# A two-layer graph-attention and mixture-of-experts kernel: two small operations of the first attention change engines, one of the second is issued later

## The chip, the cores and the metric

The kernel runs on one core of a Trainium2 chip. The metric is the device time of one execution in microseconds (us). The core has TensorE (PE; its weight loads are listed apart as PEld), VectorE (DVE), ScalarE (ACT), GpSimd (POOL) and SyncE (SP, which only issues transfers here). Each runs its own instructions in order, and they wait for one another through semaphores.

## The reference, cut to what matters

Input x holds 128 graphs of 128 nodes with 128 features. Every step adds its result to x:

```
x = x + elu(softmax(where(adj, leaky(s1_i + s2_j), -9e15)) @ h)      h = layernorm(x) @ W    one head
x = x + sum over the top 2 of 8 experts of weight * (relu(xn @ W1 + b1) @ W2 + b2)
x = x + the same attention with 4 heads of 32 columns
x = x + the same experts with gelu and softmax weights over all 8 experts
```

A layer normalisation needs the inverse deviation (variance + 1e-5)^(-1/2) of every row. elu(v) is v where v > 0 and exp(v) - 1 elsewhere.

## The kernel before, in words

All of x lies in on-chip memory (X: 128 partitions, 128 graphs, 133 columns: 128 features, then mean, inverse deviation, two expert weights and the row's number). The program has four stages, twice two: the first attention (l = 0), its experts, the second attention (l = 1), its experts. The expert stages start when all rows have been scattered to memory, sorted by pair of experts.

An attention works on quartets of four graphs, 32 of them, as a software pipeline: in step t each engine does a different phase for a different quartet. `attention_steps` runs the steps, and `step` in each engine's block is a list, written by hand, that fixes the order of that engine. One step of the first attention holds one unit of scores (128x512), one step of the second holds four.

What a step of the first attention holds, as far as it matters here:

- VectorE: the inverse of the row sums, the negated maxima of the scores (`maxima`), the weighted average (`weigh`), the two statistics of a quartet (`row_stats`, `row_moments`), `add_eps` (L916: variance plus 1e-5), `leaky`, the elu (`elu`, L969: min(ex, 1) max hp into mn), the residual (`residual`, L977: X + mn - 1), and the choice of experts. That choice is a chain of small instructions, each of which waits for the one before it by a semaphore. It works on two quartets at once: `first` and `second` in odd steps, `weights` and `place` in even ones. `place(t, 4)` (L1092) writes the row indices.
- GpSimd: `deviations` (L408: (variance + eps) to the power -0.5), then four indirect DMAs (L454) that scatter 128 rows each. Those of an even step wait for the row indices.
- ScalarE: copies from the PSUM banks, relu, the exponentials (L758), the elu's exponential (L774, ex), and the scaling of rows by the inverse deviation (L781), which waits for `rstd`.
- TensorE: transposes (the second ones of X wait for `resid_done`), projections, scores, the mixing (L594), logits and the ranks (L631, L633) within an expert pair.

In the second attention the residual is already added by GpSimd (`add_elu`, L423), the rows are scaled by GpSimd (L416), and GpSimd splits the summands of the scores (L430 to L438). negm, the negated maximum of the rectified scores, is written by `negated_leaky_max` (L933) at the end of each unit, and read by the exponentials of that unit, which ScalarE runs a unit later.

Of the kernel before, what the change touches and what calls it, by code (L numbers as in the profile page):

```python
# [30 lines left out]
ALU = mybir.AluOpType  # L31
ACT = mybir.ActivationFunctionType
AX_X = mybir.AxisListType.X

P = 128
QG = 4
# [16 lines left out]
def build_program(nc, x, adj, gnn_w, gnn_a, gate_w, gate_b, w1, b1, w2, b2, consts, out):  # L53
# [20 lines left out]
    with ExitStack() as ctx:  # L74
# [34 lines left out]
        minus_one = sb("minus_one", [P, 1])  # L109
        xn = two("xn", [P, QG, P])  # L110
# [82 lines left out]
        stats_done, moments, eps_added, rstd = sem("stats_done"), sem("moments"), sem("eps_added"), sem("rstd")  # L193
        xn_ready, means_done, centred_done = sem("xn_ready"), sem("means_done"), sem("centred_done")
# [174 lines left out]
        def _(pool):  # L369
# [12 lines left out]
            pool.memset(minus_one[:, :], -1.0)  # L382
            pool.memset(pc[:, :], 0.0)
# [18 lines left out]
            def deviations(l, t):  # L402
# [4 lines left out]
                pool.wait_ge(eps_added, n)  # L407
# [11 lines left out]
            def add_elu(q):  # L419

                rows = X[:, QG * q:QG * q + QG, 0:P]
                pool.wait_ge(elu_done, NQ + q + 1)
# [17 lines left out]
            for l in range(2):  # L440
                for t in range(-1, NQ + 8 + 2 * l):
                    if l and 0 <= t - 6 < NQ:
                        add_elu(t - 6)
# [4 lines left out]
                    if of_step(l, t):  # L448
                        deviations(l, t)
# [263 lines left out]
        def _(act):  # L713
            act.preload_act_table_set("exp_and_others")
# [10 lines left out]
            for l in range(2):  # L725
# [58 lines left out]

                def copy_x2T(t):
# [11 lines left out]
                def step(t, j, B):  # L797
                    if l == 0:
# [5 lines left out]
                        copy_h(t, j)  # L804
                        copy_x2T(t)
                        exps(t, j, 0)
# [17 lines left out]

                attention_steps(act, step, 7 + 2 * l)
# [20 lines left out]
                if l == 0:  # L846
                    act.preload_act_table_set("exp_and_others")

        @block.vector
        def _(dve):  # L850
# [29 lines left out]
            for l in range(2):  # L880
# [46 lines left out]
                def negated_leaky_max(t, j, u0):  # L927
                    q, ph, u, n, exists = unit(l, t, j, u0, None)
# [32 lines left out]
                def elu(t, j):  # L961
# [5 lines left out]
                    if l:  # L967
                        wait(dve, resid_done, NQ + t - 5)
                    dve.scalar_tensor_tensor(mn[k][:, :], ex[k][:, :], 1.0, hp[k][:, :], ALU.min,  # L969
                                             ALU.max).then_inc(elu_done, 1)  # L970

                def residual(t, j):

                    if not there(t, 4, NQ):
                        return
                    dve.wait_ge(elu_done, t - 3)
                    dve.scalar_tensor_tensor(xcols(t - 4, 0, P), mn[j % 2][:, :].rearrange("p (g d) -> p g d", g=QG),  # L977
                                             -1.0, xcols(t - 4, 0, P), ALU.add, ALU.add).then_inc(resid_done, 1)
# [116 lines left out]
                def step(t, j, B):  # L1095
                    if l == 0:
# [15 lines left out]
                        add_eps(t)  # L1112
# [3 lines left out]
                        weights(t, 1)  # L1116
# [11 lines left out]
                        for n in range(2, SECOND_LINKS):  # L1128
                            second(t, n)
# [169 lines left out]
```

## Time and profile before

| | us |
|---|---|
| median of three runs | 1409.2 (1408.48 to 1413.47) |
| the profiled execution | 1412.19 |
| its span, first to last instruction | 1410.4 |
| busy: PE, DVE, ACT, POOL | 1236.2, 1221.6, 1007.7, 852.1 |

The first attention takes about the first 300 us, its experts about 310 to 625, the second attention about 635 to 1100, counting its drain, and the last experts the rest. Busy time counts an instruction from its recorded start to its end. On VectorE and ScalarE the next instruction often starts some 0.08 us before the one before it has ended, so what an instruction costs in a full engine is the distance between two starts.

### The profile page before, as it was taken

To read this page: it belongs to the slowest core of one execution; us is meant where nothing else is said; L and a number is where in the kernel's file an instruction comes from. 1 tells how busy PE (TensorE), PEld (TensorE's weight loads), DVE (VectorE), ACT (ScalarE), POOL (GpSimd) and SP (SyncE) were. 2 spreads that over 40 slices of the span, in tenths; PEclk is the share of its full clock that TensorE was granted. 3 is DMA by queue.
4 is the path that set the end of the run, shared out by engine and by line. 5 is a ranking of instruction groups with operands and counts; after the bars stand their busy time and mean duration, and the time that the engine had idled before them with its cause. 6 is when DMAs were issued, how large, how long until landed. Compare 5 with 4: busy or idle time off the path is not lost. (4 is left out here: it accounts for less than half of the span.)

```text
span 1410.4 us, 37919 instructions
## 1 busy us (share of the span) xinstructions
PE 1236.2 (88%) x10370; PEld 1142.4 (81%) x10418; DVE 1221.6 (87%) x4845; ACT 1007.7 (71%) x3609; POOL 852.1 (60%) x865
## 2 busy tenths in 40 slices
PE   4988889717999999977999999999983699999997
PEld 4777778617999999975777888878882699999997
DVE  3899999948999999976789999999875599999997
ACT  3877777504667676656999999999970466676665
POOL 2267777775555555545447878787656355555554
PEclk9999999857999999998999999999965799999999
DMA  7811111111222222228100000000001122222221
GB/s 189 187 33 38 34 36 36 40 48 38 74 66 70 67 73 68 65 55 245 42 2 25 25 21 23 23 25 25 21 24 37 50 68 68 69 72 68 71 71 34
DMA packets 114412, 82.08 MB, mean 58 GB/s; under 512 B 23239, under 2 KB 105691, under 8 KB 114208
## 3 DMA queue, kind: packets, MB, share of 16 engines
q1 hardware_dynamic: 96096, 45.38, 12.9%
q0 software_dynamic: 18112, 34.27, 7.0%
q8 instruction: 92, 1.51, 0.5%
q14 instruction: 112, 0.92, 0.2%
HBM read 43.44 MB, written 39.66 MB: 59 GB/s over the span
## 5 line engine op out<-in xcount | busy, mean ns | idle before, releaser
L841 ACT ACTIVATE hh<-bank,wst 128x128 f32<-128x128 f32 x1240 | 354.7, 369 | 184.5 <-PE bank L694 184.5
L694 PE MATMUL bank<-xsT,wst 128*128 128x128 f32 x2480 | 331.5, 277 | 0.0
L706 PE MATMUL bank<-experts,hh 128*128 x2480 | 329.4, 276 | 1.1 <-ACT hh L841 1.1
L454 POOL DMA_INDIRECT rows_by_pair<-X,idx_rows x256 | 252.3, 985 | 113.0 <-issue 67.0
L694 PEld LDWEIGHTS bank<-xsT,wst 128*128 128x128 f32 x2480 | 305.2, 194 | 0.0
L706 PEld LDWEIGHTS bank<-experts,hh 128*128 128x128 f32 x2480 | 303.5, 193 | 1.5 <-issue 1.5
L758 ACT ACTIVATE ps<-es,negm 128x128 f32<-128x128 f32 x640 | 251.9, 421 | 11.1 <-DVE es L942 11.1
L476 POOL DMA_INDIRECT out_dram<-yo,xs x155 | 160.7, 1037 | 145.6 <-issue 80.8
L476 POOL DMA_INDIRECT between_blocks<-yo,xs x155 | 162.5, 1048 | 138.2 <-DVE yo L1250 72.0
L408 POOL TENSOR_TENSOR X<-X,neghalf 128x8 f32<-128x8 f32 (+1 forms) x77 | 118.4, 1537 | 123.0 <-DVE X L916 122.3
L594 PE MATMUL bank<-hsb,pT 128*128 128x32 f32 (+1 forms) x1280 | 177.9, 285 | 0.8 <-ACT pT L768 0.8
L594 PEld LDWEIGHTS bank<-hsb,pT 128*128 128x128 f32 x1280 | 166.4, 203 | 2.8 <-issue 1.6
L1230 DVE COPY wst<-experts 128x258 f32 x620 | 155.8, 294 | 0.4
L1227 DVE TENSOR_SCALAR xsn<-xs 128x128 f32<-128x128 f32 x310 | 110.9, 358 | 51.0 <-DMA xs<-rows_by_pair 31.9
L758 ACT ACTIVATION_READ_ACCUMULATOR ps<-es,negm 128x1 f32 x640 | 140.8, 220 | 0.0
L835 ACT ACTIVATE xsT<-bank 128x128 f32<-128x128 f32 x310 | 91.1, 294 | 63.3 <-PE bank L688 63.3
L924 DVE TENSOR_REDUCE nmx<-bank 128x4 f32<-128x512 f32 x160 | 108.5, 678 | 22.2 <-PE bank L555 12.8
L1242 DVE SCALAR_TENSOR_TENSOR ya<-bank,xs,xb 128x128 f32<-128x128 f32 x310 | 107.6, 347 | 21.1 <-PE bank L706 6.3
L688 PE MATMUL bank<-ident,xsn 128*128 128x128 f32 x310 | 86.1, 278 | 44.5 <-DVE xsn L1227 44.4
L893 DVE BATCH_NORM_STATS2 st<-X 128x6 f32<-128x128 f32 x512 | 110.4, 277 | 15.8 <-POOL X L423 9.9
L942 DVE SCALAR_TENSOR_TENSOR es<-bank,rel 128x512 f32<-128x512 f32 x160 | 108.2, 676 | 17.8 <-ACT rel L750 17.6
L575 PE MATMUL bank<-ident,ps 128*128 128x128 f32 x640 | 103.3, 285 | 20.4 <-ACT pT L768 12.2
(142 smaller groups left out, 2317.1 us busy)
## 6 DMA issues: line engine op xcount, KB each, us to landing
xs<-rows_by_pair SPq DMA_DIRECT2D x310, 66.5 KB
X<-in_x_dram SPq DMA_DIRECT2D x32, 256.0 KB, 3.9
X<-between_blocks SPq DMA_DIRECT2D x32, 256.0 KB, 3.8
experts<-in_L_ffn_W_dram SPq DMA_DIRECT2D x32, 128.0 KB, 2.5
rows_by_pair<-X,idx_rows POOLq DMA_INDIRECT x256
between_blocks<-yo,xs POOLq DMA_INDIRECT x155
out_dram<-yo,xs POOLq DMA_INDIRECT x155
rows_by_pair<-no_row SPq DMA_DIRECT2D x1, 1862.0 KB, 14.4
```

Source lines behind the costliest of these rows:

```text
L408: pool.tensor_tensor(var, var, neghalf[:, 0:len(groups), :], ALU.pow).then_inc(rstd, 1)
L454: pool.indirect_dma_start(rows_dram, bass.IndirectOffsetOnAxis(ap=idx_rows[l][:, n:n + 1], axis=0), X[:, n, :], None).then_inc(scattered, 16)
L476: pool.indirect_dma_start(result, bass.IndirectOffsetOnAxis(ap=xs[j][:, ROW - 1:ROW].bitcast(U32), axis=0), yo[j % 4][:, :], None, bounds_ ...
L594: mm = pe.matmul(O_[ph % 2][:, c], p_i, hsb[ph][:, c], start=True, stop=True)
L694: mm = pe.matmul(HH_[k][:, c * P:(c + 1) * P], wst[k][:, c // 2, (c % 2) * P:(c % 2 + 1) * P], xsT[k % 2][:, :], start=True, stop=True)
L706: mm = pe.matmul(y, hh[k % 2][:, 2 * e + c, :], w2_c.rearrange("p a d -> p (a d)"), start=(c == 0), stop=(c == 1))
L758: ins = act.activation(ps[k][:, i * P:(i + 1) * P], es[k][:, i * P:(i + 1) * P], ACT.Exp, bias=negm[ph if l == 0 else u][:, i:i + 1], accu ...
L841: ins = act.activation(hh[k % 2][:, c, :], HH_[k][:, c * P:(c + 1) * P], func, bias=wst[k][:, c // 2, HID + c % 2:HID + c % 2 + 1])
L893: ins = dve.bn_stats(st[t % RQ][:, i, g, :], graph(q, g, 0, P))
L924: dve.tensor_reduce(nmx[k][:, :], E_[k][:, :].rearrange("p (b c) -> p b c", b=4), AX_X, ALU.max, negate=True).then_inc(max_done, 1)
L1227: dve.tensor_scalar(xsn[j % 4][:, :], xs[j][:, 0:P], xs[j][:, P:P + 1], xs[j][:, P + 1:P + 2], ALU.subtract, ALU.mult).then_inc(xsn_done, 1)
L1230: copied = dve.tensor_copy(wst[j % 4][:, e, :], experts[:, bass.ds(pair[e], 1), 0:SECOND].rearrange("p a c -> p (a c)"))
```

## The change

Four edits. (1) In the first attention ScalarE computes the inverse deviation as exp(-0.5 * ln(variance + eps)), with two activations; VectorE's `add_eps` and GpSimd's power are gone there. The activation table that holds both functions is loaded once at the start. (2) In the first attention GpSimd adds mn to X with `add_elu`, and VectorE's `residual` is gone. The -1 of the elu is no longer subtracted in X; it is taken from the experts' b2 instead (-2.0 in place of -1.0). (3) VectorE's hand-written order in the first attention: `weights(t, 2)` comes behind the elu, and the last two links of `second` move into the next step. (4) In the second attention `negated_leaky_max` is issued just ahead of the next unit's `leaky`, no longer at its own unit's end.

```diff
@@ GpSimd @@
-            def add_elu(q):
+            def add_elu(l, q):
                 rows = X[:, QG * q:QG * q + QG, 0:P]
-                pool.wait_ge(elu_done, NQ + q + 1)
+                pool.wait_ge(elu_done, l * NQ + q + 1)
                 pool.tensor_tensor(rows, rows, mn[q % 2][:, :].rearrange("p (g d) -> p g d", g=QG),
                                    ALU.add).then_inc(resid_done, 1)
...
-                    if l and 0 <= t - 6 < NQ:
-                        add_elu(t - 6)
+                    q = t - 4 - 2 * l
+                    if 0 <= q < NQ:
+                        add_elu(l, q)
...
-                    if of_step(l, t):
+                    if l and of_step(l, t):
                         deviations(l, t)
@@ ScalarE @@
-            act.preload_act_table_set("exp_and_others")
+            act.preload_act_table_set("natural_log_exp_and_others")
...
+                def log_of_variance(t):
+                    groups = of_step(l, t)
+                    if l == 0 and groups:
+                        var = moment(groups, P + 1, P + 2)
+                        act.wait_ge(moments, t + 2)
+                        act.activation(var, var, ACT.Ln, bias=eps_col[:, :]).then_inc(logged, 1)
+
+                def inverse_deviation(t):
+                    groups = of_step(l, t)
+                    if l == 0 and groups:
+                        var = moment(groups, P + 1, P + 2)
+                        act.wait_ge(logged, t + 2)
+                        act.activation(var, var, ACT.Exp, scale=-0.5).then_inc(rstd, 1)
...
                         copy_h(t, j)
+                        log_of_variance(t)
                         copy_x2T(t)
+                        inverse_deviation(t)
                         exps(t, j, 0)
                         scale_rows(t)
@@ VectorE, first attention @@
-                        add_eps(t)
...
                         weights(t, 1)
+                        second(t - 1, 5)
                         leaky(t, j, 0)
                         first(t, 6)
+                        second(t - 1, 6)
                         place(t, 3)
-                        weights(t, 2)
                         first(t, 7)
                         elu(t, j)
+                        weights(t, 2)
                         second(t, 0)
+                        second(t, 1)
                         weights(t, 3)
-                        second(t, 1)
-                        residual(t, j)
+                        for n in range(2, 5):
+                            second(t, n)
                         place(t, 4)
-                        for n in range(2, SECOND_LINKS):
-                            second(t, n)
@@ VectorE, second attention @@
+                            negated_leaky_max(t, j, u)
                             leaky(t, j, u)
...
                                 place(t, 4)
-                            negated_leaky_max(t, j, u)
@@ VectorE, experts' b2 @@
-                    V.tensor_scalar(b2_all[:, :, :], b2_all[:, :, :], -1.0, None, ALU.add).then_inc(b2_less, 1)
+                    V.tensor_scalar(b2_all[:, :, :], b2_all[:, :, :], -2.0, None, ALU.add).then_inc(b2_less, 1)
```

Three places of the order. On VectorE in the first attention, before, an odd step from the elu on and then the end of the even step that follows (eq, c, code, pc, is_first, num are small tiles of the choice of experts; mn is the elu):

```order
L969 SCALAR_TENSOR_TENSOR mn<-ex,hp 128x512
L1028 TENSOR_TENSOR eq<-l,lm 128x64
L1030 TENSOR_TENSOR eq<-eq,cst 128x64
L977 SCALAR_TENSOR_TENSOR X<-mn,X 128x4x128
L1032 TENSOR_REDUCE c<-eq 128x8
...
L1088 TENSOR_REDUCE slotf<-slm 128x8
L1061 TENSOR_TENSOR num<-is_first,EX 128x16
L969 SCALAR_TENSOR_TENSOR mn<-ex,hp 128x512
L1064 TENSOR_TENSOR X<-num,den 128x8x2
L977 SCALAR_TENSOR_TENSOR X<-mn,X 128x4x128
L1092 TENSOR_SCALAR idx_rows<-slotf 128x8
```

The same two places of VectorE in the changed kernel (L988 is its elu, L1103 its row indices):

```order
L988 SCALAR_TENSOR_TENSOR mn<-ex,hp 128x512
L1039 TENSOR_TENSOR eq<-l,lm 128x64
L1041 TENSOR_TENSOR eq<-eq,cst 128x64
L1043 TENSOR_REDUCE c<-eq 128x8
...
L1052 TENSOR_TENSOR is_first<-c 128x8
L1099 TENSOR_REDUCE slotf<-slm 128x8
L988 SCALAR_TENSOR_TENSOR mn<-ex,hp 128x512
L1072 TENSOR_TENSOR num<-is_first,EX 128x16
L1075 TENSOR_TENSOR X<-num,den 128x8x2
L1103 TENSOR_SCALAR idx_rows<-slotf 128x8
```

The wide residual is gone from both, two dependent small instructions with two inputs each stand right behind the elu, and the second is_first has moved from the odd step's end into the even step.

On GpSimd in the first attention, before, two steps:

```order
L408 TENSOR_TENSOR X<-X,neghalf 128x2x4
L454 DMA rows_by_pair<-X,idx_rows 462336x133 x4
L408 TENSOR_TENSOR X<-X,neghalf 128x2x4
L454 DMA rows_by_pair<-X,idx_rows 462336x133 x4
```

And in the changed kernel:

```order
L426 TENSOR_TENSOR X<-X,mn 128x4x128
L458 DMA rows_by_pair<-X,idx_rows 462336x133 x4
L426 TENSOR_TENSOR X<-X,mn 128x4x128
L458 DMA rows_by_pair<-X,idx_rows 462336x133 x4
```

The small power of each step has given way to a wide addition, which waits for that step's elu.

On VectorE in the second attention, before, from one unit's weighted average to the next but one unit's maxima (es is the leaky scores, nmx the maxima):

```order
L957 TENSOR_TENSOR hp<-bank,rinv 128x512
L933 SCALAR_TENSOR_TENSOR negm<-nmx 128x4
L1077 TENSOR_TENSOR slm<-bank,base 128x224
L1081 TENSOR_TENSOR base<-base,bank 128x28
L942 SCALAR_TENSOR_TENSOR es<-bank,rel 128x512
```

And in the changed kernel, a unit later in the same step:

```order
L936 TENSOR_SCALAR X<-X 128x2x4
L953 SCALAR_TENSOR_TENSOR negm<-nmx 128x4
L962 SCALAR_TENSOR_TENSOR es<-bank,rel 128x512
```

negm has moved from behind the unit's other work to the instruction ahead of es.

## Rows read from the trace of the kernel before

**Rows 1.** Windows of 50 us, one per attention: length, then busy time by engine.
```profile
150.00:200.00 50.00, 44.86 (x324) 39.05 (x322) 47.60 (x228) 38.75 (x121) 36.18 (x31) 0.93 0.10 34
850.00:900.00 50.00, 47.08 (x428) 40.37 (x433) 48.71 (x180) 49.36 (x182) 39.90 (x45) 1.00 0.07 23
```

**Rows 2.** Timeline of VectorE, an odd step: start, duration, engine, line, operation.
```profile
200.04 0.17 DVE L1092 TENSOR_SCALAR idx_rows<-slotf 128x8 uint32<-128x8 f32 x1
...
205.72 0.68 DVE L969 SCALAR_TENSOR_TENSOR mn<-ex,hp 128x512 f32<-128x512 f32 x1
206.32 0.22 DVE L1028 TENSOR_TENSOR eq<-l,lm 128x64 f32<-128x64 f32 x1
206.58 0.23 DVE L1030 TENSOR_TENSOR eq<-eq,cst 128x64 f32<-128x64 f32 x1
206.72 0.69 DVE L977 SCALAR_TENSOR_TENSOR X<-mn,X 128x512 f32<-128x512 f32 x1
207.32 0.21 DVE L1032 TENSOR_REDUCE c<-eq 128x8 f32<-128x64 f32 x1
...
208.20 0.23 DVE L1039 TENSOR_TENSOR is_first<-c 128x8 f32<-128x8 f32 x1
...
208.55 0.17 DVE L949 RECIPROCAL rinv<-rowsum 128x4 f32<-128x4 f32 x1
```

**Rows 3.** Timeline of VectorE, the even step that follows.
```profile
213.03 0.17 DVE L916 TENSOR_SCALAR X<-X 128x8 f32<-128x8 f32 x1
...
214.46 0.68 DVE L969 SCALAR_TENSOR_TENSOR mn<-ex,hp 128x512 f32<-128x512 f32 x1
215.06 0.17 DVE L1064 TENSOR_TENSOR X<-num,den 128x16 f32<-128x16 f32 x1
215.18 0.69 DVE L977 SCALAR_TENSOR_TENSOR X<-mn,X 128x512 f32<-128x512 f32 x1
215.79 0.16 DVE L1092 TENSOR_SCALAR idx_rows<-slotf 128x8 uint32<-128x8 f32 x1
```

**Rows 4.** Timeline of GpSimd, the same two steps.
```profile
205.84 2.10 POOL L408 TENSOR_TENSOR X<-X,neghalf 128x8 f32<-128x8 f32 x1
...
213.29 1.75 POOL L408 TENSOR_TENSOR X<-X,neghalf 128x8 f32<-128x8 f32 x1 [0.24 <-DVE X L916]
216.75 1.03 POOL L454 DMA_INDIRECT rows_by_pair<-X,idx_rows  x1 [1.71 <-DVE idx_rows L1092]
```

**Rows 5.** Timeline of GpSimd in the second attention, two places.
```profile
727.73 1.40 POOL L423 TENSOR_TENSOR X<-X,mn 128x512 f32<-128x512 f32 x1 [1.22 <-DVE mn L969]
...
858.68 1.20 POOL L423 TENSOR_TENSOR X<-X,mn 128x512 f32<-128x512 f32 x1
```

**Rows 6.** Timeline of VectorE at the same two places.
```profile
726.89 0.69 DVE L969 SCALAR_TENSOR_TENSOR mn<-ex,hp 128x512 f32<-128x512 f32 x1 [0.68 <-ACT ex L774]
...
727.70 0.39 DVE L1036 TENSOR_TENSOR pc<-cst,code 128x224 bf16<-128x224 f32 x1
728.12 1.03 DVE L1039 TENSOR_TENSOR is_first<-c 128x8 f32<-128x8 f32 x1
...
858.79 1.12 DVE L933 SCALAR_TENSOR_TENSOR negm<-nmx 128x4 f32<-128x4 f32 x1
```

**Rows 7.** Group of L933, us 100 to 280: count, busy us, mean ns.
```profile
L933 DVE SCALAR_TENSOR_TENSOR negm<-nmx 128x4 f32<-128x4 f32 x21 | 3.2, 153 | 0.0
```

**Rows 8.** Group of ScalarE, us 100 to 280.
```profile
L795 ACT ACTIVATE EX<-lm 128x72 f32<-128x72 f32 x12 | 3.2, 263 | 1.5 <-DVE lm L1016 1.5
```

**Rows 9.** Waits, us 100 to 280: who waited for whom, us, times, longest.
```profile
ACT ps L758 <- DVE es L942: 8.6, 13, 1.0
```

**Rows 10.** Waits, us 750 to 950.
```profile
ACT rel L750 <- DVE nmx L924: 1.9, 9, 0.2
```

**Rows 11.** Timeline of GpSimd, end of the first attention.
```profile
248.97 1.03 POOL L454 DMA_INDIRECT rows_by_pair<-X,idx_rows  x1 [1.70 <-DVE idx_rows L1092]
...
310.50 0.95 POOL L454 DMA_INDIRECT rows_by_pair<-X,idx_rows  x1 [0.30 <-issue]
```

More of the change, by code:

```diff
@@ L109, in build_program @@
         minus_one = sb("minus_one", [P, 1])
+        eps_col = sb("eps_col", [P, 1])
         xn = two("xn", [P, QG, P])
@@ L193, in build_program @@
         stats_done, moments, eps_added, rstd = sem("stats_done"), sem("moments"), sem("eps_added"), sem("rstd")
+        logged = sem("logged")
         xn_ready, means_done, centred_done = sem("xn_ready"), sem("means_done"), sem("centred_done")
@@ L382, in _ @@
             pool.memset(minus_one[:, :], -1.0)
+            pool.memset(eps_col[:, :], EPS)
             pool.memset(pc[:, :], 0.0)
@@ L406, in deviations @@
                 var = moment(groups, P + 1, P + 2)
-                pool.wait_ge(eps_added, n)
+                pool.wait_ge(eps_added, t + 2)
                 pool.tensor_tensor(var, var, neghalf[:, 0:len(groups), :], ALU.pow).then_inc(rstd, 1)
@@ L823, in step @@
                                 copy_h(t, j)
+                log_of_variance(-1)
+                inverse_deviation(-1)
                 attention_steps(act, step, 7 + 2 * l)
@@ L845, in _ @@
                 tile_steps(act, tile, 1)
-                if l == 0:
-                    act.preload_act_table_set("exp_and_others")
         @block.vector
@@ L927, in negated_leaky_max @@
                 def negated_leaky_max(t, j, u0):
-                    q, ph, u, n, exists = unit(l, t, j, u0, None)
+                    q, ph, u, n, exists = unit(l, t, j, u0, "leaky")
                     if not exists:
@@ L966, in elu @@
                     dve.wait_ge(ex_done, l * NQ + t - 3)
-                    if l:
-                        wait(dve, resid_done, NQ + t - 5)
+                    wait(dve, resid_done, l * NQ + t - 5)
                     dve.scalar_tensor_tensor(mn[k][:, :], ex[k][:, :], 1.0, hp[k][:, :], ALU.min,
                                              ALU.max).then_inc(elu_done, 1)
[L972 to L978, printed above, removed]
                 def take_logits(t):
@@ L1185, in _ @@
                 row_moments(-1)
-                add_eps(-1)
+                if l:
+                    add_eps(-1)
                 attention_steps(dve, step, 7 + 2 * l)
```

## The prediction
> **What bounds the kernel now.** I read the windows by stage first. In the first attention VectorE is busy 47.60 of 50 us, TensorE 44.86 at a granted clock of 0.93, ScalarE only 38.75; in the second ScalarE is busy 49.36 and VectorE 48.71 [rows 1]. So a step of the first attention lasts as long as VectorE's list, and what counts there is the distance between starts on VectorE. The second attention is close to ScalarE's own length, and VectorE's savings count only where ScalarE waits for it. Then two steps instruction by instruction, an odd one (first half of the choice of experts) and the even one behind it [rows 2, 3], with GpSimd beside them [rows 4]. From row indices to row indices (200.04 to 215.79) a pair lasts 15.75 us. I count 12 pairs in this state, steps 7 to 30, until GpSimd's last wait for indices at 248.97; from there it issues transfer after transfer until 310.50 [rows 11], and the experts can't start before the last one.
>
> **What VectorE saves.** Odd step: the residual L977 stands between L1030 and L1032. L1030 ends at 206.81, and a dependent small instruction starts 0.04 us behind the end of its predecessor (L1028 ends 206.54, L1030 starts 206.58), so L1032 could start at 206.85 in place of 207.32: 0.47 us. The two is_first, from 208.20, leave this step. pc ended 0.04 us before them, at 208.16, and an independent successor starts about 0.08 before an end, so L949 would start at 208.08 in place of 208.55: 0.47 us. add_eps lies in a gap of the chain here: 0.1 us at most. Sum 1.0 us [rows 2].
>
> Even step: the residual costs 215.18 to 215.79, 0.61 us, and add_eps 0.2 us (0.17 and its wait) [rows 3]. Against that two is_first come in, 0.1 us each between independent instructions; and with num behind the elu, X (L1064) has to wait for num and the row indices for X, each 0.04 behind an end instead of 0.08 ahead of it: 0.12 us twice. Sum 0.81 - 0.2 - 0.24 = 0.4 us. Pair: **-1.4 us** before any contention.
>
> **What the addition on GpSimd costs VectorE.** The second attention has this addition already, L423. At 858.68 it runs until 859.88; VectorE's negm, 128x4 and with both inputs in SBUF, starts at 858.79 and ends at 859.91 [rows 5, 6], 1.12 us where its length is 153 ns [rows 7]. So a two-input instruction that comes second is held until the addition has ended.
>
> The place at 727.73 tells who comes first. The elu ends at 727.58, and the addition, which waited for it, starts 0.15 us later. pc (two inputs) has started at 727.70, 0.03 us before the addition: it lasts its normal 0.39, and the addition is the one prolonged, 1.40 in place of 1.20. The next two-input instruction, at 728.12, takes 1.03 us instead of 0.23 or less [rows 2, 5, 6]. So 0.03 us ahead wins, and 0.11 behind (negm) loses.
>
> Now the changed first attention. Odd step: the elu ends at 206.40, so the addition starts at 206.55 and runs to about 207.75. L1028 is through at 206.54; L1030 can't start before 206.58, 0.03 us late. If it loses it ends at about 207.8 in place of 206.81, 1.0 us. If it wins, the addition begins behind it and holds the next two-input one (code, two links on) instead; that costs about 0.6 us (end near 207.88 instead of 207.27). Even step: the elu ends at 215.14, the addition starts at 215.29. num runs 215.06 to 215.23, and X can start at 215.27, 0.02 us ahead. If it wins like pc, it loses nothing, and the next two-input instruction in VectorE's list (lg<-lg,gbias) comes only behind the row indices, rinv, the 0.66 us maxima, lg and the 0.68 us average, some 1.5 us later, with the addition over. If it loses, it ends at 216.52 in place of 215.44, 1.1 us. I take 1.0 in the odd step and 0 in the even one; the ends are 0 (both escape) and 2.1 us (both lose) a pair.
>
> The Trainium skill ("SBUF — State Buffer", Who interferes with whom) has this as a rule: a VectorE instruction with two SBUF inputs and a GpSimd instruction that reads SBUF exclude each other, the first to start keeping the shared ports to its end. For the addition the trace agrees, 1.12 us in place of 0.15. For the power it does not: L408 runs from 205.84 to 207.94, and the two-input instructions at 206.58 and 206.72 last 0.23 and 0.69 us, as they do elsewhere [rows 2, 4]. By the rule the power would cost a hold-up already, which the change would merely exchange; by the rows it costs none, and the one from the addition is new.
>
> Net per pair -1.4 + 1.0 = -0.4 us; 12 pairs: **-5 us**.
>
> **ScalarE's two additions.** Ln and Exp on 128x8 are no longer than the exponential on 128x72, 263 ns [rows 8]: at most 0.53 us a step. ScalarE idles 11 us in 50 [rows 1], and ahead of the exponentials alone 8.6 us in 180 [rows 9], so I take them as hidden in the full steps. Before those, while the pipeline fills and the steps go round through ScalarE and TensorE, they can delay the exponentials by up to 0.3 us in each of three or four steps: **+1 us**. rstd is read a step later and comes sooner than by a power of 1.75 us. Were the cover gone, the price would be 0.5 us in each of 37 steps, 19 us.
>
> **The end of the first attention.** From 249 us GpSimd is the bound: 40 transfers and the powers of the last steps between them [rows 11]. The additions that replace those are of like length (1.2 against 1.0 to 1.5 us), one fewer. But the addition waits for the elu, late in VectorE's step, where the power waited only for the moments; with VectorE's steps at 6 to 7 us and GpSimd's at four times 1.26 plus 1.2, 6.3 us, GpSimd now waits 0.5 us in some of steps 31 to 35. I take **+1 us** (-2 to +5).
>
> **The second attention.** With negm a unit later VectorE does two other instructions while the addition runs, worth 0.4 us in even steps and nothing in odd ones, where another two-input instruction (oh) stands there. Of that the end sees only what ScalarE waits for VectorE: 1.9 us in 200 [rows 10], 3.3 us in 350. I take **-2 us** (-4 to +1). The table load that falls away between the stages lies in a wait.
>
> **Sum.** -5 + 1 + 1 - 2 = -5 us on the profiled execution's 1412.19 (span 1410.4 and 1.8 around it), 1407. The median before is 1409.2, so the same difference gives **1404**.
>
> **Rivals.**
> - *X loses in the even step too.* Its margin is 0.02 us. Then 12 pairs cost 1.1 us more each, and the last steps 1 to 2 us: +14, so 1418, slower than before; the change turns from gain to loss once an average pair loses more than 1.4 us to the addition. For it: the margin is that of one rounding, and at 858.79 the one behind lost everything. Against it: pc won by 0.03. Chance 0.22.
> - *Hardly any hold-up* (L1030 wins and code escapes, or the wide addition gets its ports late). Then nearly 1.4 us for 12 pairs, 17, is gained, ScalarE's and the last steps' terms cancel the second attention's: 1409.2 - 19 = 1390. For it: under the power nothing is held. Against it: three of the addition's rows show it. Chance 0.14.
> - *L1030 wins, code is held.* 0.6 in place of 1.0 a pair, 5 us less: 1399. Chance 0.14.
> - *Log and exponential aren't hidden.* They stand ahead of the exponentials of the scores, and the log waits for moments of the same step. Up to 19 us more, about 1420. Against it: the idle time. Chance 0.06.
>
> **How the numbers follow.** My forecast has 0.44, with 1398 to 1411 as its own range. A measurement can tell about 0.5%, 7 us, from no change, so the bounds are 1402.2 and 1416.2. Of the forecast's 0.44, 0.14 is faster, 0.29 same, 0.01 slower. Of the first rival's 0.22, 0.14 is slower and 0.08 same; the second is faster; of the third 0.10 is faster and 0.04 same; of the fourth 0.05 is slower and 0.01 same. Faster 0.38, same 0.42, slower 0.20. The range leaves out the lower part of the second rival and the upper of the first and fourth: 1389 to 1419.
>
> **What would show it.** In the profile after, on VectorE: in odd steps the second eq behind the elu (0.23 before) at about 1.2 us, ending with GpSimd's addition; in even steps X<-num,den (0.17 before) unchanged, and the addition beside it prolonged. If X is at 1.2 us too, the first rival holds; if code is the long one, the third; if none is, the second. A pair should last about 15.4 us instead of 15.75, and GpSimd's last L454 end 2 to 4 us earlier. ScalarE's exponentials should wait for es about as before. In the second attention the long negm of odd steps should be gone with oh held in its place, and ScalarE's wait for nmx be smaller. The prediction is wrong if pairs get longer, or shorter by more than 1 us.

## The result: slower by 1.0%, and the profile after

The changed kernel took 1425.53 us (median of five runs, 1422.57 to 1429.52), the kernel before 1412.27 us beside it (1408.48 to 1414.81). The ratio is 1.0103, with an interval of 1.0083 to 1.0124. The prediction said 1404 us and a range of 1389 to 1419: the kernel became slower where a gain was forecast, and the time lies above the range. The profiled execution took 1427.75 us, with a span of 1426.0.

Of the page of the changed kernel, the busy times (share of the span, instructions) and the group of the addition (busy us, mean ns, idle time before it):

```profile
PE 1236.5 (87%) x10370; PEld 1142.2 (80%) x10418; DVE 1225.8 (86%) x4775; ACT 1018.7 (71%) x3684; POOL 824.0 (58%) x860
...
L426 POOL TENSOR_TENSOR X<-X,mn 128x512 f32<-128x512 f32 x64 | 76.1, 1189 | 119.5 <-DVE mn L988 118.9
```

VectorE lost 32 wide residuals and the first attention's additions of eps, and yet it is busy 1225.8 us, 4.2 more than the 1221.6 of before. That is the first thing to see: the remaining instructions have become longer. The windows of the changed kernel that answer to [rows 1] (length, busy time of PE, PEld, DVE, ACT, POOL, granted clock, DMA share, GB/s):

```profile
150.00:200.00 50.00, 43.47 (x318) 37.88 (x317) 47.09 (x211) 38.97 (x126) 30.37 (x30) 0.94 0.11 34
850.00:900.00 50.00, 45.43 (x419) 39.07 (x424) 48.31 (x179) 48.34 (x181) 38.41 (x44) 1.00 0.07 24
```

In the first attention VectorE runs 211 instructions where it ran 228, and is almost as busy with them (47.09, before 47.60). ScalarE is hardly fuller (38.97, before 38.75). In the second attention ScalarE has lost 1.0 us of busy time and VectorE 0.4 in the same 50 us: less work got through.

By stage, from the starts of VectorE's maxima and of the last transfers in the two profiled executions, one of each kernel:

| us | before | after | difference | predicted |
|---|---|---|---|---|
| start to the first maxima | 26.6 | 27.3 | +0.7 | } +1 |
| steps 0 to 7, filling | 45.1 | 47.3 | +2.2 | } |
| steps 7 to 29 of the first attention | 176.4 | 181.5 | +5.1 | -5 |
| from there to its last scatter | 62.3 | 61.9 | -0.4 | +1 |
| first experts and into the second attention | 337.1 | 337.1 | 0 | 0 |
| second attention, first to last maxima | 394.9 | 401.0 | +6.1 | -2 |
| its last scatters | 56.7 | 58.5 | +1.8 | 0 |
| last experts | 311.2 | 311.5 | +0.3 | 0 |

The 1.8 us of the last scatters are probably not the change's: two of the runs below that hold all four edits but for one order (num ahead, elu last) have 56.6 there, and the run with log and exponential alone, which has the old second attention, has 58.5. Two stages remain: the first attention, +8 with its filling, and the second, +6. A stage can also differ with no edit in it: in the run with log and exponential alone the second attention took 397.4 us, 2.5 more than before, all of it in the last 7 of its 128 maxima. So for the second attention the length of a pair of steps is the better measure: from maxima to maxima a pair took 25.1 us before and takes 25.6 now, in eight pairs running, which is 4 of the 6.1 us.

**Steps of the first attention, after.** Timeline of VectorE and GpSimd in the changed kernel, an even step and the odd one behind it, which answer to [rows 2, 3] (start, duration, engine, line, operation):

```profile
203.94 0.68 DVE L988 SCALAR_TENSOR_TENSOR mn<-ex,hp 128x512 f32<-128x512 f32 x1
204.71 1.18 POOL L426 TENSOR_TENSOR X<-X,mn 128x512 f32<-128x512 f32 x1 [2.44 <-DVE mn L988]
204.74 1.18 DVE L1075 TENSOR_TENSOR X<-num,den 128x16 f32<-128x16 f32 x1
206.02 0.17 DVE L1103 TENSOR_SCALAR idx_rows<-slotf 128x8 uint32<-128x8 f32 x1
...
211.63 0.68 DVE L988 SCALAR_TENSOR_TENSOR mn<-ex,hp 128x512 f32<-128x512 f32 x1
212.23 0.22 DVE L1039 TENSOR_TENSOR eq<-l,lm 128x64 f32<-128x64 f32 x1
212.40 1.18 POOL L426 TENSOR_TENSOR X<-X,mn 128x512 f32<-128x512 f32 x1 [1.12 <-DVE mn L988]
212.48 1.18 DVE L1041 TENSOR_TENSOR eq<-eq,cst 128x64 f32<-128x64 f32 x1
```

X<-num,den took 0.17 us before and takes 1.18; the second eq took 0.23 and takes 1.18. Both are held in every step from 7 to 34. What the prediction got wrong is in the second row: the elu ends at 204.62, and the addition starts at 204.71, 0.09 us behind it, where the prediction had read 0.15 from the second attention. X then starts 0.03 us behind the addition, not 0.02 ahead of it. The square bracket at 204.71 says that GpSimd had been waiting 2.44 us for this elu: it is not short of time, so its addition starts as soon as the elu releases it.

Why 0.09 us here and 0.15 in the other place? The trace shows one thing that differs. Where the addition stands directly behind GpSimd's power, it has two semaphores to wait for, that of the power and that of the elu. There the wait for the elu is an instruction of its own, and the addition starts 0.14 to 0.15 us behind the elu. Where the power is gone, or transfers stand between, the addition carries the wait for the elu itself. In the changed kernel the separate one occurs only at the start of the second attention:

```profile
L425 POOLq EVENT_SEMAPHORE  x5: 17/17/17, 686.5 to 734.8; - x5
```

In those five places the addition starts 0.14 us behind the elu, and 0.08 to 0.09 in the 31 others where it starts on the elu's release. The kernel before has the same five, and 727.73, at which the prediction read its 0.15, is one of them. (With the power left in the first attention, in the run with the addition alone below, there are 37 such instructions, and 0.14 to 0.15 us wherever the power is over in time.) So by removing the power the change itself brought the addition 0.06 us forward.

**The second attention, after.** Waits of the changed kernel over 750 to 950 us, which answer to [rows 10] (us in total, times, longest):

```profile
ACT rel L754 <- DVE nmx L944: 6.7, 16, 0.5
```

ScalarE waited 1.9 us there before [rows 10]. The timeline of VectorE and GpSimd in an odd step shows what VectorE loses:

```profile
855.70 1.92 DVE L1023 TENSOR_TENSOR oh<-eq,c 128x64 f32<-128x64 f32 x1
856.34 1.19 POOL L426 TENSOR_TENSOR X<-X,mn 128x512 f32<-128x512 f32 x1
...
858.18 0.43 POOL L435 TENSOR_TENSOR low<-sumsT,high 128x128 f32<-128x128 f32 x1
858.23 0.47 DVE L1025 SCALAR_TENSOR_TENSOR l<-oh,lm 128x64 f32<-128x64 f32 x1
...
859.40 0.43 POOL L441 TENSOR_TENSOR partsT<-low,middle 128x128 bf16<-128x128 f32 x1
859.46 0.45 DVE L1039 TENSOR_TENSOR eq<-l,lm 128x64 f32<-128x64 f32 x1
```

The same place in the kernel before, VectorE and GpSimd:

```profile
846.51 1.70 DVE L933 SCALAR_TENSOR_TENSOR negm<-nmx 128x4 f32<-128x4 f32 x1
846.98 1.20 POOL L423 TENSOR_TENSOR X<-X,mn 128x512 f32<-128x512 f32 x1
...
848.88 0.21 DVE L1014 SCALAR_TENSOR_TENSOR l<-oh,lm 128x64 f32<-128x64 f32 x1
848.91 0.46 POOL L432 TENSOR_TENSOR low<-sumsT,high 128x128 f32<-128x128 f32 x1
```

As predicted, oh is held in place of negm. Not predicted: everything behind it has slid against GpSimd's list, and two more links of the chain now start 0.05 and 0.06 us behind a two-input instruction of GpSimd and last 0.47 and 0.45 us instead of 0.21 and 0.23. In the kernel before, l started 0.03 us ahead of `low` and got through. Both held instructions, oh and the old negm, begin well ahead of the addition's recorded start, by 0.64 and 0.47 us: the rule that whoever starts first gets through does not hold for recorded starts here. From maxima to maxima the odd step took 13.19 us before and takes 13.82 now, the even step 11.93 and 11.80: the odd step loses 0.63 us and the even one gains 0.13.

### The profile page after: what moved, and what is told of

It is laid out like the page before. It is cut to its first block and busy times, and to the rows that moved or that the text cites. A ratio compares the mean times of both kernels' runs of the same rounds, so it can differ in the third digit from the quotient of the medians.

```text
span 1426.0 us, 37911 instructions
## 1 busy us (share of the span) xinstructions
PE 1236.5 (87%) x10370; PEld 1142.2 (80%) x10418; DVE 1225.8 (86%) x4775; ACT 1018.7 (71%) x3684; POOL 824.0 (58%) x860
## 5 line engine op out<-in xcount | busy, mean ns | idle before, releaser
L426 POOL TENSOR_TENSOR X<-X,mn 128x512 f32<-128x512 f32 x64 | 76.1, 1189 | 119.5 <-DVE mn L988 118.9
L579 PE MATMUL bank<-ident,ps 128*128 128x128 f32 x640 | 105.0, 288 | 22.9 <-ACT pT L772 12.1
## 6 DMA issues: line engine op xcount, KB each, us to landing
rows_by_pair<-no_row SPq DMA_DIRECT2D x1, 1862.0 KB, 15.6
```

## The experiments

Ratios are to the kernel before in the same session. "First attention" means the maxima of steps 7 to 29 (176.4 us before, 181.5 after), "second attention" its first to last maxima (394.9 and 401.0).

**Is it the 0.02 us? num ahead of the elu.** In the changed kernel num goes back to its old place.

```diff
                         first(t, 7)
-                        elu(t, j)
                         weights(t, 2)
+                        elu(t, j)
                         second(t, 0)
```

> The changed kernel with one small instruction of VectorE back in its old place: in even steps of the first attention num stands ahead of the elu again, so that X<-num,den stands right behind it and starts some 0.08 us before the elu has ended, 0.17 us before GpSimd's addition. Theory (ports held by whoever starts first): X<-num,den falls from 1.18 to 0.17 us, the addition is prolonged or delayed by at most 0.1 us instead, and about 1.1 to 1.2 us per even step are gained over some 13 steps: 12 to 16 us less than the changed kernel, about 1411. Rival (VectorE is held by the addition whatever the order, or the time comes from elsewhere): X or the instruction behind it is as long as before, and the time stays within 4 us of the changed kernel.

Measured: 1423.91 us, ratio 1.0095 (1.0064 to 1.0126), first attention 179.5. The timeline of this run, end of an even step:

```profile
203.18 0.17 DVE L1075 TENSOR_TENSOR X<-num,den 128x16 f32<-128x16 f32 x1
203.35 1.18 POOL L426 TENSOR_TENSOR X<-X,mn 128x512 f32<-128x512 f32 x1 [3.02 <-DVE mn L988]
203.46 1.10 DVE L1103 TENSOR_SCALAR idx_rows<-slotf 128x8 uint32<-128x8 f32 x1
```

X starts 0.17 us ahead of the addition and is through. The hold-up does not go: it falls on the next instruction, the row indices, which has a single input of 8 elements. So the prediction's other assumption, that behind X nothing could be held until 1.5 us later, was false too. Even with the 0.15 us it had assumed, the even step would have lost about 1 us, as the run with the addition alone shows below.

**The second attention's edit, undone and alone.** Undone, negm goes back to its unit's end in the changed kernel; alone, it is the only edit to the kernel before, and the diff is that one's (`unit` picks the unit whose negm is due).

```diff
-                    q, ph, u, n, exists = unit(l, t, j, u0, None)
+                    q, ph, u, n, exists = unit(l, t, j, u0, "leaky")
...
                                 invert_sums(*late[0:2])
-                            negated_leaky_max(t, j, u)
                             leaky(t, j, u)
...
                                 place(t, 4)
+                            negated_leaky_max(t, j, u)
```

> The changed kernel with negm of the second attention back at its unit's end; the first attention as changed. Theory (the second attention became slower by the move of negm alone): a pair of its steps goes from 25.6 back to 25.1 us, the stage from its first to its last maxima from 401 to about 395 us, in all 6 to 8 us less than the changed kernel, about 1418. Rival (the second attention is slower through something else that changed, such as the activation table or the work between the stages): within 2 us of the changed kernel.

> The kernel before with nothing but the move of negm in the second attention. Theory: 6 to 8 us slower than the kernel before, with the short instructions l<-oh,lm and eq<-l,lm held in odd steps by GpSimd's split of the sums (0.45 us instead of 0.21). Rival (the move is harmless or a gain as forecast, -2 us): -3 to +1 us.

Undone: 1424.01 us, 1.0095 (1.0065 to 1.0124), second attention 394.7. Alone: 1416.77 us, 1.0040 (1.0021 to 1.0059), second attention 400.3. By stages the edit costs 5.4 to 6.2 us in either kernel, and the medians agree for the edit alone (+0.40%). Undone, it moves the median by only 1.5 us, within the intervals and less than the 6 to 8 expected. A pair of steps is 25.1 us without the edit and 25.6 with it in all four kernels, so the stage shows the cost that the median hides.

**Log and exponential alone; the addition alone.** Both start from the kernel before. The first takes edit (1) of the change; the second takes edit (2), with the power kept on GpSimd and VectorE's order kept but for the residual; the diff is that of the second.

```diff
+            def add_elu(l, q):
...
+                    if l == 0 and 0 <= t - 4 < NQ:
+                        add_elu(l, t - 4)
...
-                        residual(t, j)
                         place(t, 4)
```

> The kernel before with the inverse deviation of the first attention as ln and exp on ScalarE, and nothing else; the residual stays on VectorE. Theory (the logarithm is harmless, the loss is the wide addition's): VectorE saves 0.1 to 0.3 us a step, 2 to 6 us less than the kernel before; in the first steps, which go round through ScalarE, up to 1.5 us are given back. Rival (ScalarE's two additions sit on the loop and cause part of the loss): slower than before by 2 us or more.

> The kernel before with the residual of the first attention added by GpSimd, behind the power in its list, and nothing else; VectorE's order is the old one without the residual. Behind the elu stand X<-num,den in even steps (0.17 us ahead of the addition, so it gets through and the row indices are held instead) and two eq in odd ones (the second is held). Theory: about 1.1 us held per step, 0.6 us saved per step: 10 to 14 us slower in the first attention's full steps, some of it hidden. Rival (the hold-up shows only in the changed order): 5 us or more faster than before.

Log and exponential alone: 1408.68 us, 0.9973 (0.9951 to 0.9996): a small gain, first attention 174.4, about what add_eps took of VectorE's list (0.1 us in each of 22 steps, an estimate from the 0.1 to 0.2 us of the prediction). The filling costs 2.3 us by step 7 (1.0 before the first maxima and 1.3 behind). The addition alone: 1425.2 us, 1.0102 (1.0065 to 1.0138), the whole loss by itself: filling 1.4 us longer, first attention 187.4, 11 us longer, and 3.4 more behind it. Its timeline, an even step and parts of two odd ones:

```profile
190.36 0.18 DVE L1065 TENSOR_TENSOR X<-num,den 128x16 f32<-128x16 f32 x1
190.60 1.19 POOL L423 TENSOR_TENSOR X<-X,mn 128x512 f32<-128x512 f32 x1 [0.25 <-DVE mn L970]
190.65 1.16 DVE L1093 TENSOR_SCALAR idx_rows<-slotf 128x8 uint32<-128x8 f32 x1
...
198.91 1.18 POOL L423 TENSOR_TENSOR X<-X,mn 128x512 f32<-128x512 f32 x1 [0.19 <-DVE mn L970]
198.93 1.24 DVE L1031 TENSOR_TENSOR eq<-eq,cst 128x64 f32<-128x64 f32 x1
...
181.59 1.19 POOL L423 TENSOR_TENSOR X<-X,mn 128x512 f32<-128x512 f32 x1
181.71 1.31 DVE L1037 TENSOR_TENSOR pc<-cst,code 128x224 bf16<-128x224 f32 x1
```

Here the addition does start 0.15 us behind the elu in the even step, as at 727.73 in the second attention. X passes, and the row indices are held behind it, as in the run above. In the odd step at 198.91 the second eq misses by 0.02 us and waits the whole addition out. In most odd steps it is another one, as at 181.59: the power, which stands ahead of the addition here, is not over when the elu is, the addition comes some 0.7 us later, and the wide pc is held, 1.31 us where it took 0.39. Of the 11 odd steps between 60 and 250 us the second eq is held in 3 and pc in 6. Whichever comes second pays about 1 us.

**Is it GpSimd's being busy, or its reading?** In the changed kernel the addition of the first attention is replaced by two writes of constants, 0.98 to 1.01 us together where the addition takes 1.18, into tiles that nothing reads then. The kernel leaves the first attention's result out of x, and only its time counts.

```diff
+                if l == 0:
+                    for k in range(2):
+                        ins = pool.memset(hh[k][:, :, :], 1.0)
+                    ins.then_inc(resid_done, 1)
+                    return
                 pool.tensor_tensor(rows, rows, mn[q % 2][:, :].rearrange("p (g d) -> p g d", g=QG),
```

> The changed kernel with the addition of the first attention left out: GpSimd writes two blank tiles of 128x512 instead, which reads nothing, and then releases the residual's semaphore. The first attention's result never reaches x. Theory (the hold-up is over the port through which GpSimd reads): eq<-eq,cst and X<-num,den behind the elu are at 0.22 and 0.17 us although GpSimd works beside them, and a pair of steps is 2 us shorter where TensorE keeps its clock. Rival (any wide GpSimd instruction holds VectorE, or its semaphore handling does): they end with the second write.

Measured: 1408.77 us (one execution), first attention 169.4. Its timeline, an even step and an odd one:

```profile
195.72 1.01 POOL L428 MEMSET hh<- 128x512 f32 x2 [3.58 <-DVE mn L993]
195.78 0.18 DVE L1080 TENSOR_TENSOR X<-num,den 128x16 f32<-128x16 f32 x1
196.06 0.20 DVE L1108 TENSOR_SCALAR idx_rows<-slotf 128x8 uint32<-128x8 f32 x1
...
202.41 0.98 POOL L428 MEMSET hh<- 128x512 f32 x2 [0.72 <-DVE mn L993]
202.52 0.22 DVE L1046 TENSOR_TENSOR eq<-eq,cst 128x64 f32<-128x64 f32 x1
...
257.01 0.67 DVE L1108 TENSOR_SCALAR idx_rows<-slotf 128x8 uint32<-128x8 f32 x1
257.13 0.52 POOL L428 MEMSET hh<- 128x512 f32 x1
```

GpSimd is at work over the same stretch, and the two-input instructions are not held: 0.18 and 0.22 us in every step. For them it is GpSimd's reading that counts. The row indices are another case. They take 0.20 us in place of 0.17 because they end 0.02 us behind the first of the two writes (it ends at 196.24, they at 196.26) and get in before the second takes over; in one step, at 257.01, they did not, and were held until 257.68, 0.03 us behind the end of the second write. So this instruction is held by GpSimd's writes too. The first attention is 12.1 us shorter than in the changed kernel. That is the least that the contention costs there, apart from what VectorE's list saves; the next experiment shows that another wait then takes its place.

**The cure: the elu last in VectorE's step.** Behind it then stand the reciprocal and the maxima, the latter reading PSUM.

```diff
                         first(t, 7)
-                        elu(t, j)
                         weights(t, 2)
...
                         place(t, 4)
+                        elu(t, j)
```

> The changed kernel with the elu as the last instruction of VectorE's step in the first attention. Behind it stand the reciprocal, the maxima, the logits and the weighted average, none with two inputs in SBUF, for some 2 us, more than the addition's 1.2. Theory: no instruction of VectorE in the first attention is longer than 0.7 us, both hold-ups (about 2 us a pair) are gone, and the first attention ends 20 to 28 us earlier than in the changed kernel: about 1400 in all, with the second attention as slow as in the changed kernel. Rival (another loop, over the residual, TensorE and ScalarE, bounds the step): 5 us gained or less, with waits of VectorE for TensorE or ScalarE in place of the hold-ups.

> The changed kernel with the elu last in VectorE's step of the first attention and negm back at its unit's end in the second. Theory: both effects add up, so the first attention ends 6 us earlier than in the kernel before and the second lasts as long as there: about 6 us (0.4%) faster than before. Rival (the parts don't add up): within 2 us of the kernel before.

With the elu last: 1413.2 us, 1.0014 (0.9995 to 1.0032), first attention 169.5, the same as with the constants, 12.0 us below the changed kernel where 20 to 28 were expected. With negm put back too: 1405.04 us, 0.9960 (0.9934 to 0.9986), second attention 394.7. The timeline with the elu last:

```profile
196.39 0.69 DVE L988 SCALAR_TENSOR_TENSOR mn<-ex,hp 128x512 f32<-128x512 f32 x1
196.99 0.17 DVE L969 RECIPROCAL rinv<-rowsum 128x4 f32<-128x4 f32 x1
197.08 0.66 DVE L944 TENSOR_REDUCE nmx<-bank 128x4 f32<-128x512 f32 x1
197.16 1.18 POOL L426 TENSOR_TENSOR X<-X,mn 128x512 f32<-128x512 f32 x1 [2.67 <-DVE mn L988]
```

The addition runs beside the maxima and neither is longer for it. Yet the first attention is only 6.9 us shorter than before, where 1.4 us in each of 11 pairs is 15.4. Windows of four steps of this run, and a row of its timeline in the second of them:

```profile
149.92:157.51 7.59, 6.91 (x38) 6.12 (x39) 7.32 (x37) 5.63 (x18) 5.06 (x5) 0.78 0.11 37
157.51:166.08 8.57, 7.82 (x67) 6.99 (x65) 6.81 (x36) 7.26 (x26) 5.06 (x6) 1.00 0.10 32
166.08:173.67 7.59, 6.88 (x51) 5.86 (x51) 7.32 (x38) 7.04 (x24) 5.06 (x6) 1.00 0.12 38
173.67:180.83 7.16, 6.25 (x52) 5.66 (x52) 6.60 (x36) 5.85 (x20) 5.07 (x6) 1.00 0.12 40
...
160.69 0.39 DVE L1088 TENSOR_TENSOR slm<-bank,base 128x224 f32<-128x224 f32 x1 [1.20 <-PE bank L637]
```

The first pair lasts 16.16 us, the second 14.75. In the first step of the first pair the granted clock of TensorE was 0.78 on average, part of it at the lower of its two levels (1.2 and 2.4 GHz), and in the step behind it VectorE waited 1.20 us for the ranks (slm, which is `place(t, 0)`). Over 100 to 240 us this wait is 8.3 us, where it was 3.8 in the kernel before. The wait for TensorE has taken the place of the one for GpSimd.

**That wait: the ranks read later.** To the last kernel, `place(t, 0)` and `place(t, 1)` one row_stats later. The other kernel of this pair rearranges the second attention, negm right behind its maxima and the small links of the choice of experts later in odd steps; a third takes both.

```diff
                         negated_leaky_max(t, j, 0)
-                        place(t, 0)
                         row_stats(t, 1)
                         first(t, 1)
-                        place(t, 1)
+                        place(t, 0)
                         row_stats(t, 0)
                         first(t, 2)
+                        place(t, 1)
                         weights(t, 0)
```

> As e7, with place(t, 0) and place(t, 1) of the first attention each behind one more set of row statistics, so that VectorE no longer waits for TensorE's ranks (8.1 us in 140 in e7). Theory (with the hold-ups gone, that wait, longest where TensorE runs at its lower clock, is what keeps back the rest of the gain): the wait is gone and the first attention ends 4 to 8 us earlier than in e7. Rival (a loop over TensorE and ScalarE takes its place, or GpSimd's transfers do): 0 to 2 us, with VectorE waiting elsewhere.

> As e7 (elu last in the first attention), and in the second attention negm stands right behind its maxima, and oh, l, and the links after them come later in the odd step, so that no two-input instruction of VectorE is due while GpSimd adds. Theory (in the second attention ScalarE is the bound, busy 98.7%): the long instructions of VectorE (1.1 to 1.7 us) disappear, VectorE idles instead, and of that only ScalarE's waits for it come back, at most 4 us: 1 to 4 us less than e7. Rival (VectorE is the bound there, as the loss of 6 us by one move suggests): 10 us or more less than e7.

> e8 and e10 together. Theory: the gains add up, 5 to 12 us less than e7, so about 1394 to 1400 where the kernel before has 1410.

The ranks later: **1392.21 us, 0.9860 (0.9815 to 0.9904)**, better than both kernels, 13 us below the run without this edit, where 4 to 8 were expected. The rearranged second attention: 1417.65 us, 1.0028 (1.0006 to 1.0050), about 10 us worse than without it by the two ratios, where a gain was expected; its second attention took 402.8 us, 8 more than without it. Both: 1400.68 us, 0.9918 (0.9892 to 0.9944), which is the gain of the one and the loss of the other.

Why the rearrangement lost shows in its timeline, an even step:

```profile
807.77 1.47 DVE L953 SCALAR_TENSOR_TENSOR negm<-nmx 128x4 f32<-128x4 f32 x1
808.01 1.19 POOL L426 TENSOR_TENSOR X<-X,mn 128x512 f32<-128x512 f32 x1
...
809.16 0.68 DVE L977 TENSOR_TENSOR hp<-bank,rinv 128x512 f32<-128x512 f32 x1
```

and in its waits over 750 to 950 us:

```profile
ACT rel L754 <- DVE nmx L944: 11.1, 9, 1.4
```

negm is the held one again in these steps, though it starts 0.24 us ahead of the addition, and it now stands ahead of the wide hp, which has one input in PSUM and could have run beside the addition. ScalarE waits 11.1 us for the maxima where it waited 1.9 in the kernel before, and 1.7 in the run that this one started from. Where the held instruction stands counts as much as which one it is.

**How much belongs to the ranks alone?** The same edit to the kernel before.

> The kernel before, with the one edit of e10_place_later: the first two links of place in the first attention each one row_stats later. It tells how much of e10's 12.8 us belongs to that edit alone. In the kernel before, VectorE waits for TensorE's ranks 3.8 us in us 100 to 240 (8 times, up to 0.7), where the kernel that e10 changed waited 8.1 us (9 times); the granted clock over that stretch is 0.92 in the one and 0.94 in the other. Theory A (the wait alone counts, pair by pair): the first attention, maxima 7 to 29, goes from 176.4 to about 171 us, and the kernel to about 1408, so that most of e10's lead over the kernel before belongs to the changes of engine. Theory B (what e10 won was mostly a step short enough, and a TensorE busy enough, that its granted clock stays at full): here VectorE's list is 1.4 us a pair longer, TensorE still pauses, the clock stays below 1.00 in this stretch and the gain is 0 to 5 us. Theory C: the clock stays at 1.00 here as well; then the first attention takes 160 to 165 us, the kernel about 1398 to 1401, and the moves to GpSimd and ScalarE account for the remaining 6 to 9 us of e10 only. I hold A and B together for likelier than C.

Measured: 1403.78 us, 0.9953 (0.9935 to 0.9970), first attention 169.8. Windows of 100 to 240 us, first of the kernel with the elu last and negm back, then of the one with the ranks later as well, then of this one:

```profile
100.00:240.00 140.00, 126.04 (x930) 111.52 (x928) 126.14 (x631) 116.05 (x370) 91.22 (x91) 0.94 0.11 36
```

```profile
100.00:240.00 140.00, 128.24 (x1023) 113.30 (x1022) 135.14 (x684) 125.87 (x408) 102.18 (x101) 1.00 0.12 40
```

```profile
100.00:240.00 140.00, 122.75 (x938) 105.07 (x937) 137.29 (x675) 111.81 (x337) 105.49 (x91) 1.00 0.12 37
```

and the wait of VectorE for the ranks in the same stretch, of the first two:

```profile
DVE slm L1088 <- PE bank L637: 8.1, 9, 1.4
```

```profile
DVE slm L1088 <- PE bank L637: 0.5, 1, 0.5
```

The expectation's theory A had the first attention's time (169.8 against 171) and theory C the clock (1.00, from 0.92 in the kernel before). Both halves belong together: with the ranks later TensorE's clock holds in either kernel and VectorE's list is what remains. In this kernel that list fills the stretch, 137.29 us of 140, and a pair takes 15.44 us (169.8 in 11). With the change of engines and the elu last the pair is 14.15 us (155.7 in 11). The difference, 1.28 us a pair, is what the two moves and the changed order are worth together once nothing is held and hardly anything waits for TensorE; in the whole kernel it is 0.986 against 0.9953.

## Why the prediction was wrong, step by step

- *VectorE's list gets 1.4 us a pair shorter.* Right within 0.1: 1.28 us a pair between the last two kernels, in which VectorE hardly waits for TensorE (they differ in the elu's place too).
- *The addition holds a two-input instruction that comes second, and lets one pass that comes first.* The first half is right in every timeline above. The second is right where the addition was waiting for the elu (the first attention, and 727.70), and not where it stands behind transfers: there oh, 0.64 us ahead of its recorded start, and negm, 0.24 ahead, are held. The kernel before had this row already, negm at 846.51, 0.47 us ahead and 1.70 us long. The prediction did not read it.
- The Trainium skill ("SBUF — State Buffer", Who interferes with whom) states that the first to start keeps the ports for its whole length, and that an instruction of GpSimd that only writes does not hold two-input ones; the constants agree with the latter, 0.18 and 0.22 us beside them, and by the recorded starts the trace agrees with the former except behind transfers, as just said. It also says of tensor_scalar that it can enter modes, when its operands meet their conditions, in which it contends with GpSimd; the row indices agree, 1.10 and 1.16 us beside the addition, and held beside the constants as well. With the power, the trace goes on disagreeing with the rule of the full instruction, as [rows 2, 4] did.
- *The odd step loses 1.0 us.* Right: 1.18 in place of 0.23.
- *The even step loses nothing, since X starts 0.02 us ahead.* **This step failed**, and with it the sign. It had two terms, and both were wrong. The addition starts 0.09 us behind the elu and not 0.15, so X is second, by 0.03 us; and had X been first, the row indices would have been held (1.10 us when num stands ahead of the elu, 1.16 with the addition alone). The prediction looked only for two-input instructions behind the elu. The 0.15 was read at one row of another stage, where GpSimd waited for the elu in a separate instruction. That the margin failed by a few hundredths was a matter of chance; that the step was worth nothing was wrong either way. Its first rival, with its 0.22, had the right mechanism (1.1 us a pair more, 12 pairs, +14) and came to 1418, since it kept the second attention's gain. Measured, the pair went from 16.04 to 16.50 us on average (the 15.75 of the prediction was one pair), where a gain of 1.4 and losses of 0.95 and 1.0 give +0.55. The second rival's sum doesn't hold together: a gain of 17 us is 1392, not 1390.
- *ScalarE's log and exponential are hidden.* Right in the full steps (the run with them alone is 2.0 us faster there); the filling was mis-sized, 2.3 us with them alone and 2.9 in the changed kernel where 1 was taken. Not all of it need be theirs: with the addition alone the filling is 1.4 us longer.
- *The end of the first attention, +1.* It was -0.4.
- *The second attention, -2 (-4 to +1).* **This step failed too**: +6.1, and +5.4 for that edit alone. The prediction gave the even step a gain of 0.4 us, and it is 0.13. It saw that oh would be held in place of negm in the odd step and priced the exchange at nothing; that step loses 0.63. It did not follow VectorE's list behind that place. From hp to the leaky scores it went from 2.48 us (845.79 to 848.27) to 2.75 (854.87 to 857.62); from there to the maxima, with l now held by `low`, from 0.74 to 1.00. Together that is 0.53 us of the odd step's 0.63, ahead of the maxima for which ScalarE waits.

With the pair priced at +0.55 for 11 pairs and the measured filling and second attention, the sum is +6 + 3 + 6 = 15 us, against 15.6 in the profiled executions.

What remains open: why the granted clock of TensorE falls in some pairs of one kernel and in none of another. Its busy time in the windows above is 126, 128 and 123 us, and the clock is 0.94, 1.00 and 1.00, so these sums don't order them. That the clock holds when the ranks are read later is measured in two kernels; by which way is not shown. Nor is it shown how much of that edit's gain comes from the clock and how much from the wait alone.

## What to carry to other kernels

Taking a wide operation off a full VectorE and giving it to GpSimd is worth only what VectorE's next instructions leave of it: look at every small instruction with inputs in SBUF that stands within an operation's length behind the one that releases GpSimd, a tensor_scalar with one input too, and put work on PSUM there. A margin of a few hundredths of a microsecond read at another place is not a margin; price the case in which it is lost, and ask what is held next if it is won. And when such a hold-up is cured, measure what VectorE waits for next: here moving the two readers of TensorE's ranks one set of row statistics later was worth 7 us of the first attention in one kernel and 14 in the other, beside the cure's 12.

## What the runs showed of the hardware

- GpSimd's addition started 0.08 to 0.09 us behind the elu where it carried the wait for it itself, and 0.14 us where that wait was an instruction of its own, 31 and 5 times in the changed kernel.
- A tensor_scalar of 128x8 with one input in SBUF and integer output lasted 1.10 and 1.16 us beside GpSimd's addition. Beside its constants it ended only 0.02 to 0.03 us behind the write under way: 0.20 us in 13 of 14 steps with both writes, 0.67 in one, where it takes 0.17 alone. Two-input instructions were held by the addition and not by the constants.
- A held instruction can start well ahead of the addition's recorded start: oh at 855.70 lasts to 857.62, with the addition recorded at 856.34; negm at 807.77 with the addition at 808.01; and, in the kernel before, negm at 846.51 with the addition at 846.98. In these places GpSimd had a transfer to issue just before. The transfer alone does not do it: in the kernel before, oh started 7 times inside such a transfer with no addition behind it, and lasted 0.22 to 0.25 us. What holds VectorE in those first 0.2 to 0.6 us is not shown.
